# Who makes the row one-hots of the last four blocks: two of four move from GpSimd to VectorE

### What does this kernel compute?

```python
h = x @ W.T + ((x @ A_b.T) @ B_b.T) * s_b            # A_b, B_b, s_b by adapter_idx
logits = h @ gate_w.T
w = softmax(logits); _, sel = top_k(sigmoid(logits), 4)
w = w[sel] / w[sel].sum()
cw_large[t, sel] += w;  cw_small[t, sel // 2] += w
moe(h, Wg, Wu, Wd, cw) = sum over e of (silu(h @ Wg_e) * (h @ Wu_e) * cw[:, e]) @ Wd_e
out = x + moe_large + 0.05 * moe_small
```

### What was edited?

In the last group (blocks 12 to 15) GpSimd makes `row_hot` for pick 1 only. Picks 2 and 3 of these blocks are made by VectorE, two operations of 128 x 128 behind each of the last four `tile_hot` operations; TensorE waits for them by a semaphore of their own.

```diff
     POOL_HOTS = TOP_K - 1
+    VECTOR_HOTS = 2
...
+        vector_row_hots = sem("vector_row_hots")
...
             for b in range(BLOCKS):
                 pool.wait_ge(rows_placed, b // UNROLL + 1)
-                for k in range(TOP_K - POOL_HOTS, TOP_K):
+                for k in range(TOP_K - POOL_HOTS, TOP_K if b < BLOCKS - UNROLL else TOP_K - VECTOR_HOTS):
                     ins = pool.tensor_scalar(row_hot[:, b, k, :], iota_half[:, :], slot_row[:, b, k:k + 1],
                                              token_value[:, b:b + 1], ALU.is_equal, ALU.mult)
                 ins.then_inc(pool_row_hots, 1)
...
             for b in range(BLOCKS):
                 make_tile_hot(b)
+                if b >= BLOCKS - UNROLL:
+                    for k in range(TOP_K - VECTOR_HOTS, TOP_K):
+                        ins = dve.tensor_scalar(row_hot[:, b, k, :], iota_half[:, :], slot_row[:, b, k:k + 1],
+                                                token_value[:, b:b + 1], ALU.is_equal, ALU.mult)
+                    ins.then_inc(vector_row_hots, 1)
...
                 pe.wait_ge(tile_hots, b + 1)
+                if b >= BLOCKS - UNROLL:
+                    pe.wait_ge(vector_row_hots, b - BLOCKS + UNROLL + 1)
                 for k in range(TOP_K):
                     last = pe.matmul(table, row_hot[:, b, k, :], tile_hot[:, b % RING, :, k], start=False, stop=False)
```

### What did one profiled run look like?

How to read it: one execution, slowest core, us unless ns; L and a number is a source line. 1 busy time by engine, 2 the same in 40 slices (tenths; PEclk the granted TensorE clock), 3 DMA queues, 4 the chain that set the end, 5 groups by cost and what they waited for, 6 DMA issues and landing times.

```text
span 351.9 us, 6755 instructions
## 1 busy us (share of the span) xinstructions
PE 299.5 (85%) x1789; PEld 250.5 (71%) x1789; DVE 211.7 (60%) x699; ACT 142.6 (41%) x419; POOL 219.4 (62%) x301
## 2 busy tenths in 40 slices
PE   4999484988999999999999999999999999991000
PEld 2455343364788888899999999999999999990000
DVE  1158459994776766555655556555565555650795
ACT  0437166672334323344444444544444444441000
POOL 4006957947588887667777776777677777752000
PEclk9999878789999999999999999999999999997555
DMA  6999999523124242453333333333333333323998
GB/s 230 438 348 311 321 266 321 160 76 93 46 75 139 73 145 75 137 163 111 111 118 106 116 116 103 119 114 108 102 102 121 116 102 121 114 68 94 386 414 343
DMA packets 19219, 58.28 MB, mean 166 GB/s; under 512 B 4592, under 2 KB 7408, under 8 KB 19056
## 3 DMA queue, kind: packets, MB, share of 16 engines
q1 hardware_dynamic: 10784, 33.95, 28.4%
q0 software_dynamic: 7680, 23.60, 21.5%
q10 hardware_dynamic: 720, 0.30, 0.3%
HBM read 41.98 MB, written 15.86 MB: 164 GB/s over the span
## 4 chain that ended last, share of the span: by engine, by line
PE 74%; DMA 11%; DVE 9%; SPq 2%; issue 1%; ACT 1%; POOL 0%; POOLq 0%; DVEq 0%; ACTq 0%
PE bank L1105 16%; PE bank L1121 12%; PE bank L1156 8%; PE bank L1158 8%; PE bank L1114 5%; PE bank L1081 5%; DMA y_back<-y_rows 4%; DMA h_rows<-h_sb 4%; PE bank L1152 4%; PE bank L980 4%; PE bank L1136 3%; PE bank L1138 2%; PE bank L968 2%; PE bank L1153 2%; SPq L359 2%; PE bank L988 1%
## 5 line engine op out<-in xcount | busy, mean ns | idle before, releaser
L422 POOL DMA_INDIRECT y_rows<-y_sb,scatter_index x80 | 82.1, 1027 | 37.2 <-issue 21.3
L415 POOL DMA_INDIRECT h_tile<-h_rows,gather_table x80 | 78.3, 978 | 31.2 <-issue 17.7
L567 ACT ACTIVATE tileT_high<-tileT 128x256 fp32r<-128x256 f32 x80 | 33.3, 416 | 98.6 <-DVE tileT L900 98.6
L1105 PE MATMUL bank<-w_high,tileT_high 128*128 (+1 forms) x160 | 71.4, 446 | 0.0
L1121 PE MATMUL bank<-w_large_up,tileT 128*128 x256 | 62.6, 326 | 0.0
L410 POOL TENSOR_SCALAR row_hot<-iota_half,slot_row,token_value 128x128 f16<-128x128 f16 x48 | 38.2, 812 | 31.0 <-DVE slot_row L765 31.0
L892 DVE TENSOR_TENSOR tileT_low<-tileT,tileT_high 128x256 fp32r<-128x256 f32 x80 | 34.0, 426 | 38.7 <-ACT tileT_high L567 38.7
L932 DVE COPY hiddenT<-bank 96x128 f32<-96x128 f32 (+1 forms) x80 | 25.2, 314 | 51.4 <-PE bank L1138 51.4
L1121 PEld LDWEIGHTS bank<-w_large_up,tileT 128*128 128x128 f32 x256 | 43.4, 190 | 3.5
L1105 PE MATMUL bank<-w_low,tileT_high 128*128 (+1 forms) x160 | 45.4, 284 | 0.0
L596 ACT ACTIVATE y_sb<-bank,h_tile 128x256 f32<-128x256 f32 x64 | 30.6, 479 | 25.9 <-PE bank L1158 25.9
(11 more groups left out here) (172 smaller groups left out, 518.9 us busy)
## 6 DMA issues: line engine op xcount, KB each, us to landing
y_back<-y_rows SPq DMA_DIRECT2D x16, 512.0 KB, 10.6
w_large_up<-large_up SPq DMA_DIRECT2D x8, 768.0 KB, 17.8
w_small_up<-small_up SPq DMA_DIRECT2D x1, 4096.0 KB, 15.2
w_large_down<-large_down SPq DMA_DIRECT2D x8, 384.0 KB, 18.1
h_rows<-h_sb SPq DMA_DIRECT2D x4, 640.0 KB, 14.2
xT<-x_blocks SPq DMA_DIRECT2D x4, 512.0 KB, 6.9
w_small_down<-small_down SPq DMA_DIRECT2D x8, 256.0 KB, 18.6
x_back<-x_rows SPq DMA_DIRECT2D x4, 512.0 KB, 3.9
```

What stands on the lines that cost most here:

```text
L415: pool.indirect_dma_start(h_tile[:, t % H_RING, :], None, h_dram[:, :], bass.IndirectOffsetOnAxis(gather_table[:, t:t + 1].bitcast(U32), 0))\
L422: pool.indirect_dma_start(y_dram[:, :], bass.IndirectOffsetOnAxis(scatter_index[:, j:j + 1].bitcast(U32), 0), y_sb[:, j, :], None).then_in ...
L567: nc.scalar.activation(tileT_high[:, t % 2, :, :], tileT[:, t % 2, :, :], ACT.Copy)\
L1105: last = pe.matmul(out, rows[:, j, part, :], rhs(w, part), start=t < MIXED and c == 0 and n == 0, stop=c == KC - 1 and n == len(small) - 1 ...
```

### What were the times without the change?

| what | value |
|---|---|
| time, median of 3 runs | 352.88 us (352.14 to 354.71) |
| the profiled execution: its time, its span | 353.87 us, 351.9 us |
| TensorE matmul busy | 299.5 us (85%) |
| VectorE busy | 211.7 us (60%) |
| GpSimd busy | 219.4 us (62%) |
| ScalarE busy | 142.6 us (41%) |
| chain that ended last | TensorE 74%, DMA 11%, VectorE 9%, GpSimd 0% |

### What was expected?

The prediction took VectorE's chain through the sixteen tile_hots to gather_table to set the routing stage's pace. Eight added operations, 1.0 to 1.6 us, against at most a few tenths back: 352.9 + 1.2 makes about 354.1 us, range 352.6 to 355.6.

### Faster or slower?

New time over old: 1.0046, so close to no change.

The kernel took 354.86 us (median of 20 runs, 353.79 to 356.63) against 353.56 us before (median of 20). The ratio is 1.0046, 95% interval 1.0030 to 1.0062: about 1.6 us slower (353.56 x 0.0046; interval 1.1 to 2.2; the two medians lie 1.3 us apart). The profiled execution took 354.84 us, its span is 353.0 us, 1.1 us over that of before.

The account below looks back on a forecast made before the run.

Parts of the forecast that it names:

- GpSimd was off the chain, so taking work from it gives nothing directly: Routing stage, 63 to 80 us: GpSimd idles 5.62 us until gather_table; removing its eight operations only lengthens that idle time.
- Eight operations at 0.12 to 0.20 us, 1.0 to 1.6 us in all: Between tile_hot 12 and the steps to gather_table: eight added float16 VectorE operations lengthen the chain by 1.0 to 1.6 us.
- Against it at most a few tenths, from VectorE's steps beside an idle GpSimd: VectorE's steps from 68 to 74 us may run faster beside idle GpSimd, returning at most a few tenths of a microsecond.
- The forecast of 1.2 us: Whole kernel: the net loss the prediction added to 352.9 us, giving about 354.1 us.
- The tiles move by that much, and the loop gives nothing back: From gather_table on: first gather and tiles move by the added 1.0 to 1.6 us; the TensorE-paced tile loop recovers nothing.
- The row of 3.24 us: Between gather_table and the first tile: the time the prediction gave for the first gather's data, on the chain.
- TensorE entering the tiles at a lower clock: At tile entry: another 1.5 us, if one-hots also cost 2.6 us in all; about 357 us, over 1% slower, chance 0.05.

### Why was the prediction right?

The main cause of the slowdown is that the eight one-hots hold VectorE 1.57 us longer on the chain that leads to gather_table: from the first tile_hot to the step behind the last hot VectorE took 6.07 us instead of 4.50. With the eight made by VectorE in a buffer that nobody reads, and GpSimd's work as before, the stage lost 1.61 us again and the kernel was 2.2 us slower (interval 1.4 to 3.0); with sixteen made by VectorE it lost 3.09 us. With the eight made in one run ahead of the first tile_hot, so that TensorE never waits for one, VectorE still took 1.75 us more, so TensorE's waits are not the loss.

- **GpSimd was off the chain, so taking work from it gives nothing directly.** Right. Its idle time ahead of the first gather grew from 5.62 to 13.24 us, and the gather went on waiting for gather_table.
- **Eight operations at 0.12 to 0.20 us, 1.0 to 1.6 us in all.** Right, at the upper end: 1.57 us, 0.20 us each. One takes 308 ns from start to end, more than the float32 operation of the same shape (226 ns) that the estimate started from. The two are not alike: the one-hot takes two values per partition and does two steps (compare, multiply), the other compares with one constant. Which of the differences costs the time was not shown, only that float16 did not make it cheaper than that row.
- **Against it at most a few tenths, from VectorE's steps beside an idle GpSimd.** The mechanism was right and the size too small: 0.67 us (6.95 to 6.28 us from the first addition of 128x512, where VectorE begins to place the slots, to the first tile_hot). With the one-hots given to ScalarE, so that this term is left alone, the stage ran 0.66 us shorter, and gather_table came 0.70 us earlier as counted from slot_row, the last event ahead of all that the change does; the kernel was 0.5 us faster, with an interval that holds zero. With GpSimd's one-hots put back the stage took 6.95 us again. Cost less pay-back, 1.57 - 0.67, is the 0.90 us that gather_table lost in the trace. The forecast of 1.2 us had the cost a little too low and the pay-back clearly too low; that the two lean opposite ways is luck.
- **The tiles move by that much, and the loop gives nothing back.** Right: 0.90 us at gather_table, 1.0 us at the end, both counted from slot_row. The row of 3.24 us, which the prediction took for the data of the first gather, belongs to the second: before, TensorE began the first tile without a wait for its data and then stood idle for 1.00 us for the second tile's. The sum does not use it.
- **TensorE entering the tiles at a lower clock** was, with one-hots at 318 ns (eight are 2.5 us, not 2.6), the way to a slower end, priced at 1.5 us, for which no row was given. In the profiled execution of the change it did not happen: the granted clock was 1.00 from 76 to 85 us. With the eight in the unread buffer it did: the clock fell to 0.50 in the stretch from 75 to 76 us, before the first of TensorE's waits for a one-hot (0.23 us each, from 77.3 us), and rose again between 82 and 83 us, and the first tile copy came 0.85 us later after gather_table than before (with sixteen on VectorE 1.17 us). The waits alone do not bring it: the change has the same three waits at 1.00.

The forecast of 354.1 us started from 352.9 us, the median of three runs of before; over twenty it is 353.6, which accounts for most of the rest of the way to 354.9. The timed loss of 1.6 us (1.1 to 2.2) is larger than the 1.0 us of the trace. Whether other executions of the change meet the low clock that its profiled one did not was not shown; it stays open. The granted clock averaged over a whole execution does not settle it: the fastest of the twenty (353.79 us) and the slowest (356.63 us) both show 0.930.

### What carries over to other kernels?

Before work is moved from one engine to another, ask which of the two the chain of waits runs through: 6.6 us taken off GpSimd, which was waiting anyway, cost 1.57 us on VectorE, which was not. Then ask what the relieved engine was slowing down: here its operations lengthened the neighbour's, and the relief paid back two fifths of the cost. When a kernel's early stages drift by a microsecond or two from run to run, measure an effect of half a per cent as a distance from the last event ahead of the change, not as a time from the start.

### What did the runs show of the hardware?

Several of VectorE's operations are longer while GpSimd's one-hots run beside them, and not in proportion to their length: a float32 TENSOR_TENSOR of 128x512 took 824 ns beside them and 691 alone, an integer TENSOR_SCALAR of 128x64 318 and 196, a cast of 128x64 385 and 195. Not every one is hit: the MAX8 operations took 175 to 176 ns in the traces before and after, and the first addition of 128x512 took 692 ns in both, with GpSimd busy. In the trace before:

```profile
L827 DVE TENSOR_TENSOR key<-key,key_base 128x512 f32<-128x512 f32 x1 | 0.7, 692 | 0.0
```

The Trainium skill (SBUF — State Buffer, section Who interferes with whom) says that a VectorE instruction with two SBUF inputs, or in a mode that uses both ports, contends with GpSimd for a port pair that the two share, and that whoever issues first gets it for the whole instruction while the other fully blocks. The traces agree only in part. MAX8, with one input, is not hit, but that first addition has two inputs in SBUF and is not hit either. And the size differs: GpSimd's one-hots take 0.79 us each and run back to back, and the lengthenings named here are 0.12 to 0.19 us.

The Trainium skill (VectorE: DVE Perf Modes, section on the TRN2 errata) gives a float32 tensor_tensor (N + 151) cycles at 0.96 GHz, 691 ns for 512 elements. The trace agrees to the nanosecond where GpSimd is idle.

The granted clock of TensorE fell to 0.50, the level of 1.2 GHz, in this stage before too, at about 76 us, in the middle of its run of short matmuls, and was back at 1.00 between 79 and 80 us (window, its length, busy time and instructions of PE, granted clock, DMA share, GB/s):

```profile
75.00:76.00 1.00, 1.00 (x17) 0.94 0.92 321
76.00:77.00 1.00, 1.00 (x17) 0.50 0.06 16
...
79.00:80.00 1.00, 1.00 (x5) 0.86 0.00 0
```

It fell likewise with the eight one-hots in the unread buffer, with them in one run ahead of the first tile_hot, and with sixteen on VectorE; in the trace of the change and in that with ScalarE it did not fall there at all. What sets these two apart is how long TensorE stood idle just ahead of the short matmuls: 0.36 and 0.46 us, against 1.39, 1.42, 2.53 and 1.41 us in the four. Before, and after:

```profile
73.44 4.96 PE L1065 MATMUL bank<-tile_hot,row_hot 128*128 128x80 f16 x64 [1.39 <-DVE tile_hot L846]
```

```profile
72.87 4.24 PE L1074 MATMUL bank<-tile_hot,row_hot 128*128 128x80 f16 x52 [0.36 <-DVE tile_hot L848]
```

It stayed low for about 3 us where the short matmuls then ran without a wait (before, and with the one-hots in one run ahead), and until 82 and 84 us where TensorE waited for VectorE's one-hots between them (the unread buffer, and sixteen). That is one trace of each kernel, and no run changed the idle time or the waits alone: that they decide it is not shown.
